# Expert weight loads three and four wait for the first four blocks' token rows

### What is the reference?

```python
x = L0_attn_hidden_states                    # 8 x 512 x 256
xn = _layernorm(x)
x = x + _L0_attn_ref(xn, Wq, Wk, Wv, Wo, bo) + _L0_ffn_ref(xn, ...)

def _L0_attn_ref(hidden_states, ...):        # 32 heads of 64, linear attention
    q, k, v = relu(proj(Wq)), relu(proj(Wk)), proj(Wv)
    kv = jnp.einsum('bhsd,bhse->bhde', k, v)
    out = jnp.einsum('bhsd,bhde->bhse', q, kv) / normalizer
    return out @ Wo + bo

def _L0_ffn_ref(x, ...):                     # causal attention, 16 heads of 16, then experts
    x = x + softmax_attention(_rmsnorm(x, w_ln1)) @ Wo.T
    return x + _moe(_rmsnorm(x, w_ln2))

def _moe(x_flat, Wr, Wg, Wu, Wd):            # 8 experts, 2 for each token
    top_logits, top_idx = jax.lax.top_k(x_flat @ Wr.T, 2)
    probs = jax.nn.softmax(top_logits, axis=-1)   # the rows' weights cw
    hg, hu = x_flat @ Wg[e].T, x_flat @ Wu[e].T   # 512 wide, for each expert e
    y = (jax.nn.silu(hg) * hu) @ Wd[e].T
    return sum_over_experts(cw * y)
```

### What was edited?

Before GpSimd issues the weight loads of the third and fourth block (`RAW` is 4), it waits for all four semaphores that the first four row loads raise (`XR` is 4). All else stays.

```diff
                     else:
                         w.on("pe", ("AV", PAIRS - 1))
+                    if 2 <= j < RAW:
+
+                        for n in range(XR):
+                            pool.wait_ge(xj_in[n], 16)
                     if j < E:
                         pool.dma_start(raw_e[SLOT[j]], we[j * P:(j + 1) * P]).then_inc(raw_e_in[SLOT[j]], 16)
```

### What did one profiled run look like?

One profiled execution on the slowest core, in us unless ns is written; L12 is line 12 of the kernel. 1 busy time (PEld: TensorE's weight loads), 2 busy tenths in 40 slices (PEclk: granted clock), 3 DMA queues, 4 the chain that ended last, 5 costly groups with the idle time before them and its releaser, 6 DMA issues.

```text
span 329.0 us, 5702 instructions; the slowest of 8 cores (311.5 to 329.1 us)
## 1 busy us (share of the span) xinstructions
PE 273.3 (83%) x2291; PEld 250.1 (76%) x2291; DVE 165.0 (50%) x390; ACT 128.6 (39%) x242; POOL 87.2 (26%) x103
## 2 busy tenths in 40 slices
PE   0694399906999999999979995069999999999982
PEld 0483289904879999999979995059999999999972
DVE  2697869933799779675575630111312211323134
ACT  1953023403697889885454532002221122312110
POOL 7073031403011014031153484001132035432120
PEclk9999599975999999999999999559999999999997
DMA  5739999993000012116104033951769657885034
GB/s 156 196 93 131 129 145 194 291 116 90 24 33 35 3 35 66 34 34 221 42 26 130 32 100 64 297 170 34 224 238 393 249 217 216 332 338 215 26 100 124
DMA packets 23066, 45.99 MB, mean 140 GB/s; under 512 B 6560, under 2 KB 15776, under 8 KB 21120
## 3 DMA queue, kind: packets, MB, share of 16 engines
q1 hardware_dynamic: 19632, 19.00, 29.9%
q0 software_dynamic: 3264, 26.63, 22.5%
q10 hardware_dynamic: 144, 0.00, 0.0%
HBM read 36.87 MB, written 5.55 MB: 129 GB/s over the span
## 4 chain that ended last, share of the span: by engine, by line
PE 65%; DMA 11%; SPq 9%; POOL 6%; DVE 4%; issue 2%; ACT 2%; ACTq 0%; DVEq 0%
PE ring L535 33%; PE ring L530 19%; DMA qstack<-x_places 4%; SPq L341 4%; POOL Wa_lo L478 3%; PE ring L556 3%; PE ring L561 3%; DMA bias<-bo 3%; PE ring L678 2%; DMA kstack<-qk_parts 2%; PE ring L564 2%; SPq L349 2%; POOL x_places L485 2%; PE ring L540 2%; DMA qstack<-m_rows 1%
## 5 line engine op out<-in xcount | busy, mean ns | idle before, releaser
L478 POOL TENSOR_TENSOR Wa_lo<-raw_a,Wa_hi 128x512 fp32r<-128x512 f32 x32 | 42.2, 1330 | 139.8 <-ACT Wa_hi L738 139.7
L738 ACT ACTIVATE exps<-ring 128x512 f16<-128x512 f32 (+1 forms) x97 | 52.4, 610 | 48.1 <-PE ring L535 32.3
L530 PE MATMUL ring<-Wa_hi,xT_hi 128*128 128x256 f32 x128 | 37.9, 296 | 0.0
L979 DVE TENSOR_TENSOR exps<-exps 128x512 f16<-128x512 f32 x40 | 27.2, 687 | 21.2 <-ACT exps L738 21.0
L530 PE MATMUL ring<-Wa_lo,xT_hi 128*128 128x256 f32 x128 | 36.1, 282 | 0.0
L530 PE MATMUL ring<-Wa_hi,xT_lo 128*128 128x256 f32 x128 | 36.1, 282 | 0.0
L1081 DVE TENSOR_TENSOR exps<-ring,exps 128x512 f32<-128x512 f32 x15 | 10.4, 692 | 43.6 <-PE ring L535 43.6
L738 ACT ACTIVATE Wa_hi<-raw_a 128x512 fp32r<-128x512 f32 x32 | 19.4, 629 | 24.5 <-DMA raw_a<-wa 23.9
L872 DVE TENSOR_REDUCE minus_max<-ring 128x1 f32<-128x384 f32 (+3 forms) x56 | 26.4, 530 | 2.2 <-PE ring L564 2.1
L556 PE MATMUL ring<-kstack,qstack 96*128 96x256 bf16 (+3 forms) x64 | 16.5, 344 | 10.0 <-DMA kstack<-qk_parts 9.9
L530 PEld LDWEIGHTS ring<-Wa_hi,xT_hi 128*128 128x128 f32 x128 | 24.4, 190 | 0.5
(11 more groups left out here) (207 smaller groups left out, 647.2 us busy)
## 6 DMA issues: line engine op xcount, KB each, us to landing
raw_a<-wa SPq DMA_DIRECT2D x32, 256.0 KB, 3.1
qk_parts<-we POOLq DMA_DIRECT2D x2, 1536.0 KB, 12.2
qstack<-we POOLq DMA_DIRECT2D x2, 1536.0 KB, 8.8
kstack<-we POOLq DMA_DIRECT2D x2, 1536.0 KB, 10.3
exps<-we POOLq DMA_DIRECT2D x2, 1536.0 KB, 12.2
x_places<-zeros SPq DMA_DIRECT2D x1, 1920.0 KB, 24.1
qstack<-x_places SPq DMA_DIRECT2D x15, 128.0 KB, 5.5
qstack<-qk_parts SPq DMA_DIRECT2D x12, 128.0 KB, 6.7
```

Source lines behind the costliest of these rows:

```text
L478: last = nc.gpsimd.tensor_tensor(Wa[1][:, c % 2, j, :], raw_a[:, j, :], Wa[0][:, c % 2, j, :].bitcast(F32), ALU.subtract)
L530: last = nc.tensor.matmul(to, left(a, c), right(b, c), start=n == 0, stop=n == len(pairs) - 1)
L738: return nc.scalar.activation(to, src, func, **kw)
L979: last = nc.vector.tensor_tensor(lo, ex[:, Z_AT[s] % ER, :], hi, ALU.subtract)
```

### What were the times without the change?

| what | value |
|---|---|
| time, median of 3 (range) | 332.01 us (331.02 to 336.18) |
| the profiled execution's own time, and its span | 331.16 us, 329.1 us |
| spans of cores 0, 3, 4, 7 | 328.6, 329.1, 329.0, 327.9 us |
| spans of cores 1, 2, 5, 6 | 314.6, 311.5, 312.4, 315.2 us |
| TensorE busy on the slowest core | 273.3 us, 83% |
| GpSimd busy on the slowest core | 87.2 us, 26% |
| loads of one expert's weights (`kstack<-we`, x2, 1536.0 KB) | 10.3 us from issue to landing |
| loads of a block's token rows (`qstack<-x_places`, x15, 128.0 KB) | 5.5 us from issue to landing |

### Faster or slower?

Faster: a run takes 2.5% less time than it did.

The changed kernel takes 323.61 us (median of 4, 322.98 to 324.47); the kernel before, run beside it, 332.49. The ratio is 0.975, with a 95% interval from 0.970 to 0.980: 2.5% faster, about 8.9 us. The experiments ran on other chips; in the last five of them several cores of most executions had a mean granted clock of 0.81 to 0.90, so these five are read by the waits in their traces, up to the third block's transposes, and hardly by their times.

What follows compares the result with a forecast made beforehand. Late cores were taken as bound by a DMA wait for rows behind weights; core 3: 329.1 - 10.8 - 1 + 1 = 318.3 us, plus 2.1 and a little for the median, about 320.5 us, range 315 to 327.

Steps and rivals of the forecast that it cites:

- The late cores are bound by row loads behind weight loads: Cores 0, 3, 4, 7: 128 KB of rows wait behind 3 MB of weights; 13.0 us gap in the third block's transposes.
- Third block's transposes on core 3 at 206.3 us, span 318.3: Rows leave from 203.7 us and land in about 2.5; transposes at 206.3 instead of 217.1, 10.8 us gained.
- 1 us gained from the clock: Half clock during core 3's long wait for the rows should partly go: 1 us gained.
- 1 us lost on later weights: Third block's weights start about 3.5 us later, take 10.3 each, leaving 1.5 us to spare; 1 us charged.
- The early cores lose 2 or 3 us at most and stay at 312 to 317: The four early cores: later weights cost them at most 2 or 3 us; they end at 312 to 317 us.
- The sum was made for core 3 and taken for the kernel's: Core 3's span of 318.3 us plus 2.1 and a little for the median gave the kernel's time, about 320.5 us.
- SyncE's own issue stalls as another cause: Stalls, 2.40 us before core 3's row load, make rows slow: still landing at 217, time 334 to 336 us; slower 0.04.

Runs made afterwards that it cites:

- the last five of them: Kernel before with 4 KB weight packets, 332.93 us; change, 336.13; weights before scatters, 333.48; weights ahead of rows, 329.31 profiled; that with 4 KB packets, 347.15.

### Why was the prediction right on the cause and 3 us short on the slowest core?

The main cause of the measured 2.5% is this: on some cores the two weight loads of 1,536 KB were issued 0.9 to 2.1 us before the third block's row load had been handed over, and then the third block's transposes started 14.8 to 16.7 us after the core's first row load was issued, instead of 4.5 to 5.1. The change makes the weights wait for the rows' landing, and the transposes start 4.6 to 6.7 us after the first row load's issue on all cores. With the weights put ahead of the rows on every core, all eight waited 10.7 to 12.7 us; with the weights loaded before the scatters, none waited over 5.6 us, and the kernel took 321.66 us against 330.24 on the same chip.

What put the weights in front on just four cores the prediction did not ask. In each pair of cores (0 and 1, 2 and 3, 4 and 5, 6 and 7) the one that read its rows second was late: with the neighbour's weights in flight it handed its first three row loads over in 3.7 to 4.5 us and not in 2.3 to 2.6, and its own weights passed it. This is read from the traces; no run tests it alone.

- *The late cores are bound by row loads behind weight loads.* Right. The prediction spoke of rows waiting behind 3 MB; more closely, the engines serve both queues in turn, on core 3 46 weight packets to 45 small ones in 2 us, and with 12 KB to 1 KB that is nearly as bad. On the other late cores a stretch in which only weights pass comes first: on core 0 from 208 to 211 us 63 weight packets and 1 small one. The Trainium skill, DMA: Bandwidth & Descriptors, section "Queues, rings and completion order", has each DMA engine going round its queues packet by packet; by that rule, the trace agrees once the turns have begun, at both packet sizes (with weight packets of 12 KB 45 to 45 in 2 us, with 4 KB 143 to 140); the stretch of weights alone is a thing the runs show beside it.
- *Third block's transposes on core 3 at 206.3 us, span 318.3.* Measured 207.03 and 318.7, close in part by luck. The load left at 202.13 and not at 203.7, as SyncE's stall before it shrank from 2.40 to 0.90 us, and it took 4.76 us and not 2.5. From its issue to the third block's transposes it was 4.1 to 4.9 us on the three cores whose neighbour's weights had just gone out, 2.8 to 3.4 us on the other five, all with the small load of the rows' tails (1,920 pieces) ahead of them.
- *1 us gained from the clock.* It was 0.3: from the third block's transposes to the end core 3 took 112.0 us before and 111.7 after. The granted clock still fell to half with the short wait (0.57 from 209 to 213 us on core 3 after and 0.50 on core 6; 0.50 from 209 to 221 on core 3 before), so the expert stage began at half speed either way.
- *1 us lost on later weights.* Not there. On core 3 the third block's matmuls came 13.25 us after the transposes and waited for no load. Where its landing can be followed (cores 4 to 7), the third block's weight load took 7.6 to 8.0 us, not the 10.3 reckoned with. In the sum this term and the clock's had cancelled.
- *The early cores lose 2 or 3 us at most and stay at 312 to 317.* This failed. Core 1 went from 314.6 to 315.0 us and core 2 from 311.5 to 310.3, but core 5 went from 312.4 to 317.8 and core 6 from 315.2 to 322.0, and core 6 is now the slowest. On core 6, 3.3 us are a later first row load, 2.0 the wait for the rows (6.4 us for 4.5, with the neighbour's weights issued 0.1 us after its first row load) and 1.4 all that follows (112.2 for 110.8; the granted clock was 0.50 or 0.51 from 209 to 215 us, and before it was 0.50 from 205 to 207 us and 0.78 in the next two). Its matmuls waited for no weights.
- *The sum was made for core 3 and taken for the kernel's.* This is the step that cost the 3 us: 320.5 us forecast, 323.61 measured. The metric is the maximum of eight cores, and the late cores had hidden a second spread. Before, core 0 issued its first row load 2.2 us after core 3 (202.61 and 200.43) and still began the third block within 0.3 us of it (217.43 and 217.10), as its wait for the rows was 1.9 us shorter. With these long waits gone, a late scatter counts in full. Core 6 issued its first row load at 203.35, 3.0 us after core 3, and its span is 322.0 where core 3's is 318.7.
- *SyncE's own issue stalls as another cause.* The stall is a link in the chain and no rival to it: on core 3 it held the third row load back until 203.72 us, when the weights had gone out at 203.01. With the small load of the tails behind the rows and not ahead of them the stalls were gone and the rows were through in 3.3 to 5.1 us, and yet the kernel took 329.98 us beside 330.24, as the weights then held the tails for up to 16.01 us. What costs the time is the weights near the small loads.

What stays open: whether the weights' later start costs a part of a per cent (the kernel with the weights before the scatters had a ratio of 0.970 to the change's 0.975, intervals overlapping), how a neighbour's weight loads slow a core's small ones, and where the spread of the scatters, 195.1 to 203.4 us over the cores, comes from; none was tried further.

### What carries over to other kernels?

Where a small load that the next stage needs goes out at about the same time as a big prefetch that nobody needs yet, let the prefetch wait for the small load's landing, or move it to a stretch where the queues are idle; to be issued a microsecond ahead is not enough (two cores with the small load 0.9 to 1.0 us ahead had it in 4.75 and in 16.01 us). If the cores of a program fall into two groups, compare one core of each instruction by instruction: the order of two issues may be all that differs. Then look whether the groups go by pairs of neighbours, and what the neighbour was loading. And work out the sum for every core, not for the slowest, since a wait that equalises cores hides a spread that comes back once it is gone. The Trainium skill, DMA: Bandwidth & Descriptors, section "Issuing engines are not separate DMA queues", says that loads started from different engines share the same DMA engines and interleave; the trace agrees, with GpSimd's queue at 99.0% of the 16 engines' time while SyncE's got 7.8%.

### What did the runs show of the hardware that was not expected?

- Less than 1 us in the order of two issues was worth 10 us. With the weight load 0.1 us ahead of the end of the third row load's issue a core waited 4.5 us, with 0.9 us ahead 14.8 us. It is no clean threshold: with one weight load instead of two, 0.5 us ahead gave 6.9 us on one core and 0.6 us ahead 13.2 us on another.
- The late cores went by pairs: in 13 executions of the kernel before, 33 of 52 pairs of neighbours had one core over 323 us and none had two.
- With the weights in packets of 12 KB issued 1.5 to 2.3 us ahead of the first row load, the first row packet passed 3.9 to 4.6 us after that load's issue, against 0.9 to 1.0 us in the changed kernel; only then did the turns begin.
- Splitting a load of 12 KB rows into three of 4 KB rows raised the packets of the other queue from 45 to 140 in 2 us, but did not shorten the wait for 512 of them (11.2 to 14.2 us against 10.7 to 12.7).
